# Token mixer with routed experts: stage boundaries in another order, experts of 192 as 128 + 64

**Profile.** How to read it: one execution, slowest core, us unless ns; L and a number is a source line. 1 busy time by engine, 2 the same in 40 slices (tenths; PEclk the granted TensorE clock), 3 DMA queues, 4 the chain that set the end, 5 groups by cost and what they waited for, 6 DMA issues and landing times. The chain is left out here.

```text
span 1825.0 us, 52175 instructions
## 1 busy us (share of the span) xinstructions
PE 1646.5 (90%) x17620; PEld 1535.2 (84%) x17620; DVE 1411.5 (77%) x4209; ACT 1024.1 (56%) x1941; POOL 976.0 (53%) x1287
## 2 busy tenths in 40 slices
PE   3899999928999999999999999639999999969998
PEld 3899999927888888888888888539999999958887
DVE  3788888834888888888888888647888888838888
ACT  2344434406777777777777777314554555525554
POOL 1588777731466566666666565625666666631110
PEclk9999999969999999999999999769999999979999
DMA  7777777640222222222222222267777777759996
GB/s 176 242 247 269 248 214 267 225 113 22 65 85 86 84 83 84 84 84 83 86 84 83 83 86 81 78 136 215 218 218 217 220 219 219 219 162 291 291 294 223
DMA packets 176781, 295.86 MB, mean 162 GB/s; under 512 B 44269, under 2 KB 127642, under 8 KB 176492
## 3 DMA queue, kind: packets, MB, share of 16 engines
q1 hardware_dynamic: 137580, 219.47, 41.4%
q0 software_dynamic: 27040, 60.66, 10.2%
q10 hardware_dynamic: 12000, 13.59, 2.2%
HBM read 194.46 MB, written 99.16 MB: 161 GB/s over the span
## 5 line engine op out<-in xcount | busy, mean ns | idle before, releaser
L140 PE MATMUL emb_ps<-w_tok_parts,pat_high 121*128 121x384 f32 x1176 | 339.1, 362 | 37.2 <-DVE pat_low L172 37.1
L978 POOL DMA_INDIRECT y_rows_dram<-y_x,dest_i x244 | 234.3, 960 | 177.6 <-DVE y_x L1049 136.8
L503 POOL DMA_INDIRECT slots_dram<-x,posi x256 | 255.0, 996 | 130.8 <-issue 130.8
L142 PE MATMUL emb_ps<-w_tok_parts,pat_low 121*128 121x192 f32 x1176 | 295.9, 252 | 0.0
L220 ACT ACTIVATE pat_high<-pat 121x1536 fp32r<-121x1536 f32 x98 | 145.9, 1489 | 200.0 <-DMA pat<-patches 196.8
L140 PEld LDWEIGHTS emb_ps<-w_tok_parts,pat_high 121*128 121x128 f32 x1176 | 222.7, 189 | 38.5 <-issue 34.7
L142 PEld LDWEIGHTS emb_ps<-w_tok_parts,pat_low 121*128 121x128 f32 x1176 | 226.6, 193 | 0.0
L172 DVE TENSOR_TENSOR pat_low<-pat,pat_high 121x1536 fp32r<-121x1536 f32 x98 | 172.3, 1758 | 30.7 <-ACT pat_high L220 27.8
L197 POOL TENSOR_TENSOR vare_one<-mv_one,eps 128x1 f32<-128x1 f32 x98 | 127.6, 1302 | 96.7 <-DVE mv_one L166 96.7
L1038 PE MATMUL yp_x<-w_x,hT_x 96*128 96x192 f32 x976 | 178.8, 326 | 0.1
L1080 ACT ACTIVATE xT_high_x<-tp_x 96x512 fp32r<-96x512 f32 x122 | 72.5, 594 | 173.6 <-PE tp_x L1019 173.6
(11 more groups left out here) (221 smaller groups left out, 4606.2 us busy)
## 6 DMA issues: line engine op xcount, KB each, us to landing
pat<-patches SPq DMA_DIRECT2D x98, 726.0 KB
w_x<-w_experts SPq DMA_DIRECT2D x122, 288.0 KB
x_x<-slots_dram SPq DMA_DIRECT2D x122, 194.0 KB, 2.6
y_c<-y_rows_dram SPq DMA_DIRECT2D x38, 576.0 KB, 6.6
h_sb<-seq_dram SPq DMA_DIRECT2D x64, 194.0 KB, 2.5
x_c<-x_dram POOLq DMA_DIRECT2D x38, 288.0 KB, 6.1
hs_c<-h_dram SPq DMA_DIRECT2D x38, 288.0 KB, 4.3
out_dram<-hs_c ACTq DMA_DIRECT2D x38, 288.0 KB, 4.1
```

The costliest lines, as they stand in the source:

```text
L140: pe.matmul(ps[i][:, :, :].rearrange("p a c -> p (a c)"), high[i][:, t, :], w_parts[:, t, :, :].rearrange("p a c -> p (a c)"), start=(t == ...
L142: last = pe.matmul(ps[i][:, 0, :], low[i][:, t, :], w_parts[:, t, 0, :], start=False, stop=(t == kt - 1))
L503: pool.indirect_dma_start(slots, bass.IndirectOffsetOnAxis(ap=posi[i % 2][:, n, t:t + 1], axis=0), x2[i][:, t, 0:ROW], None).then_inc(sent ...
L978: pool.indirect_dma_start(y_rows, bass.IndirectOffsetOnAxis(ap=dest_i[c % R][:, n:n + 1], axis=0), y[c % R][:, n, :], None).then_inc(y_st[ ...
```

**Timings so far.**

| | before |
|---|---|
| time, median of 3 runs (lowest to highest) | 1833.09 us (1828.41 to 1833.55) |
| the profiled execution: time, span | 1826.66 us, 1825.0 us |
| busy of the span: PE, DVE, ACT, POOL | 1646.5, 1411.5, 1024.1, 976.0 us |
| mean granted TensorE clock | 0.965 |
| PE busy in 200 to 380 us (embedding) | 176.85 of 180 us |
| PE busy in 380 to 420 us | 6.16 of 40 us |
| PE busy in 600 to 1000 us (attention) | 384.25 of 400 us |
| last indirect store of attention issued, first row load of the experts | 1196.38 us, 1210.63 us |

**Computes.**

```python
h = einsum('bnf,fd->bnd', patches, W)             # (64, 196, 1452) x (1452, 192), windows of 22 x 22 x 3
h = concatenate([h, txt], axis=1)                 # (64, 228, 192)
h = h + attention(layernorm(h))                   # 12 heads of 16, four token groups that share 8 tokens
x = layernorm(h).reshape(-1, 192)                 # 14592 tokens
shared = square(relu(x @ w_fc)) @ w_pr
scores = sigmoid(x @ router_w.T)                  # 8 experts
idx = top_k(scores + balance_bias, 2)
tw = scores[idx]; tw = tw / tw.sum()
routed = sum_k tw_k * (square(relu(x @ w1[idx_k])) @ w2[idx_k])   # w1, w2: 8 x 192 x 192
out = h + shared + routed
```

**Patch.** The first half of the patch weights is loaded and split ahead of the first chunk, the second half behind it; text and zero rows are loaded after the seventh chunk, and GpSimd stores the text rows in mid-stage. In attention the splitting of the projection weights waits for these weights alone, the constant tables are made after the first image's split, empty rows are built by GpSimd and stored by one DMA each from SyncE during images 6 to 13, and the tile list is made ahead of the last image's row numbers. The experts' weights are loaded and split once, into SBUF, and each tile copies its 640 columns from there. The routed stage handles 192 as 128 + 64, has no hardware loop, and shares its PSUM reads between VectorE and ScalarE. A chain of semaphores with a count each becomes one semaphore in four places.

```diff
             def load(k, i):
                 sp.dma_start(pat[i][:, :, :], patches[k * RING + i, :, :, :]).then_inc(pat_in[i], 16)
+                if isinstance(k, int) and k == i == 0:
+                    load_w(1)
+                if isinstance(k, int) and k == 0 and i == RING - 1:
+                    load_rest()
...
+            load_w(0)
             steps(sp, load)
-            for gg in range(2):
-                sp.dma_start(seq[:, 128 * gg + 126 - n_txt:128 * gg + 126, :], words[B * gg:B * gg + B, :, :]).then_inc(rest_out, 16)
...
+            def text():
+                finish(TXT_AT + 1, words, *all_)
+                for gg in range(2):
+                    pool.dma_start(seq[:, 128 * gg + 126 - n_txt:128 * gg + 126, :], words[B * gg:B * gg + B, :, :]).then_inc(words_out, 16)
...
         def zero_rows(eng, row, n, sent_):
-            eng.dma_start(to[:, :, 0:CH], zrow[:, :, :]).then_inc(sent_, 16)
-            eng.dma_start(to[:, :, CH:ROW], nobody[:, n, :, :]).then_inc(sent_, 16)
+            eng.dma_start(to, empty[:, n, :, :]).then_inc(sent_, 16)
...
+                if 6 <= s < 6 + E:
+                    zero_rows(sp, E * REGION + (s - 6) * SLOTS, E + s - 6, pad_sent)
+                if 16 <= s < 16 + E:
+                    sp.dma_start(up_raw[:, s - 16, :], w_up[s - 16, :, 0:256]).then_inc(experts_in, 16)
...
+                    sp.dma_start(w_down[:, s - 16, :, :], w_down_in[s - 16, :, :, :]).then_inc(experts_in, 16)
...
-            for e in range(E):
-                zero_rows(act, E * REGION + e * SLOTS, E + e, tail_st)
+            def split_weights():
+                act.wait_ge(qkv_in, 48)
...
+            act.wait_ge(experts_in, 80 * E)
+            for e in range(0, E, 2):
+                act.activation(experts_split[:, e:e + 2, 0:256], up_raw[:, e:e + 2, :], ACT.Copy).then_inc(experts_rounded, 1)
...
+                if b == B - 1:
+                    make_plan()
...
         # routed experts: SyncE
-                sp.dma_start(w[i][:, :, :, :], w_experts[bass.ds(e, 1), :, :, :, :].rearrange("o p w k n -> (o p) w k n"))\
+                sp.dma_start(w[t % R][:, :], experts_split[:, bass.ds(e, 1), :].rearrange("p o c -> p (o c)").bitcast(F32)).then_inc(w_in[t % R], 16)
...
         # TensorE
+            def up(t):
+                for n, (wp, xp) in enumerate(((a_high, xa), (a_low, xa), (a_high, xl), (b_high, xb), (b_low, xb[0:H, :]))):
+                    pe.matmul(hp[i][:, 0:SLOTS], wp, xp, start=(n == 0), stop=(n == 4))
+                for col, rows, first in ((384, slice(0, A), 0), (576, slice(0, H), SLOTS)):
+                    for n in range(I):
+                        last = pe.matmul(hp[i][H * n:H * n + H, SLOTS:SLOTS + 128], w[t % R][rows, col:col + H],
+                                         xT[i][rows, first + n * 128:first + (n + 1) * 128], start=(first == 0), stop=(first > 0))
...
+            def down(t):
+                expert[t] = pe.value_load(tile_i[0:1, 1, t:t + 1], min_val=0, max_val=E - 1)
+                pe.wait_ge(sq_done, t + 1)
+                wait(pe, y_first, t - 1)
+                wait(pe, y_second, t - 1)
+                for n in range(I):
+                    pe.matmul(yp[i][:, n, 0:CH], hT[i][:, n * 128:(n + 1) * 128], down_weights(t, slice(0, A), 0), start=True, stop=False)
+                pe.matmul(yp[i][:, 0, 0:CH], hT[i][0:H, SLOTS:SLOTS + 128], down_weights(t, slice(0, H), 1), start=False, stop=True)
+                last = pe.matmul(yp[i][:, 1, 0:CH], hT[i][H:128, SLOTS:SLOTS + 128], w[t % R][H:128, 448:SPLIT], start=False, stop=True)
...
         # VectorE, then ScalarE
+                dve.tensor_copy(y[t % R][:, 0, :], yp[t % 2][:, 0, 0:CH]).then_inc(y_first, 1)
+                    dve.tensor_tensor(xT_low[i][:, :], xT[i][:, 0:SLOTS], xT_high[i][:, 0:SLOTS], ALU.subtract)
...
+                    act.activation(y[(t - 1) % R][:, 1, :], yp[(t - 1) % 2][:, 1, 0:CH], ACT.Copy).then_inc(y_second, 1)
+                    act.activation(xT[i][:, :], tp[i][:, :], ACT.Copy)
+                    act.activation(xT_high[i][:, :], tp[i][:, :], ACT.Copy).then_inc(x_high, 1)
+                    act.activation(relu[i][:, :], hp[i][:, 0:SLOTS + 128], ACT.Relu).then_inc(relu_ev, 1)
```

More of the change, by code:

```diff
@@ L21 @@
 FULL = ROW + 2
+SPLIT = 640
 SEQ = CH + 2
@@ L124, in _ @@
                 store(rounds - 1, i)
-            sp.wait_ge(row_ready, TXT_AT + 1)
-            for gg in range(2):
-                sp.dma_start(seq[:, 128 * gg + 126 - n_txt:128 * gg + 126, :], words[B * gg:B * gg + B, :, :]).then_inc(rest_out, 16)
-            sp.wait_ge(rest_out, 48)
+            sp.wait_ge(rest_out, 16)
+            sp.wait_ge(words_out, 32)
             for i in range(RING):
@@ L172, in chunk, with split_w @@
                 dve.tensor_tensor(low[i][:, :, :], pat[i][:, :, :], high[i][:, :, :], ALU.subtract).then_inc(low_ready, 1)
+                if isinstance(k, int) and k == i == 0:
+                    split_w(1)
                 if not isinstance(k, int) or k * RING + i >= 2:
                     evacuate(k, i - 2)
+            def split_w(n):
+                dve.wait_ge(w_high, n + 1)
+                dve.tensor_tensor(w_parts[:, halves[n], 1, :], w[:, halves[n], :], w_parts[:, halves[n], 0, :], ALU.subtract).then_inc(w_ready, 1)
             dve.memset(zpad[:, :, :], 0.0).then_inc(zpad_set, 1)
-            for n, half in enumerate(halves):
-                dve.wait_ge(w_high, n + 1)
-                dve.tensor_tensor(w_parts[:, half, 1, :], w[:, half, :], w_parts[:, half, 0, :], ALU.subtract).then_inc(w_ready, 1)
+            split_w(0)
             def text():
@@ L210, in chunk @@
                     rows(k, i - 2)
-            steps(pool, chunk, lambda: finish(TXT_AT + 1, words, *all_))
+            def text():
+                finish(TXT_AT + 1, words, *all_)
+                pool.wait_ge(row_ready, TXT_AT + 1)
+                for gg in range(2):
+                    pool.dma_start(seq[:, 128 * gg + 126 - n_txt:128 * gg + 126, :], words[B * gg:B * gg + B, :, :]).then_inc(words_out, 16)
+            steps(pool, chunk, text)
             for i in (RING - 2, RING - 1):
@@ L220, in chunk, with round_w @@
                 act.activation(high[i][:, :, :], pat[i][:, :, :], ACT.Copy).then_inc(high_ready, 1)
-            for n, half in enumerate(halves):
+                if isinstance(k, int) and k == i == 0:
+                    round_w(1)
+            def round_w(n):
                 act.wait_ge(w_in[n], 16)
-                act.activation(w_parts[:, half, 0, :], w[:, half, :], ACT.Copy).then_inc(w_high, 1)
+                act.activation(w_parts[:, halves[n], 0, :], w[:, halves[n], :], ACT.Copy).then_inc(w_high, 1)
+            round_w(0)
             steps(act, chunk)
@@ L344, in attention_and_routing @@
         begun = sem("begun_a")
-        plan, pad_ready, pad_sent, tail_st = (sem(n) for n in ("plan", "pad_ready", "pad_sent", "tail_st"))
+        plan, pad_sent, empty_set = (sem(n) for n in ("plan", "pad_sent", "empty_set"))
         block = ctx.enter_context(nc.Block())
-        CONSTS = 23
-        CONST_IN = 16 * 10
+        CONSTS = 17
+        CONST_IN = 16 * 7
         ROUTE, PLACE = 7, 3
+        up_raw = sb("up_raw", [128, E, 256])
+        experts_in, experts_rounded = sem("experts_in"), sem("experts_rounded")
         def steps(eng, step):
@@ L356, in pad @@
         def pad(eng, experts):
-            eng.wait_ge(pad_ready, 1)
+            eng.wait_ge(plan, 1)
             for e in experts:
@@ L470, in _, with rsqrt @@
             last.then_inc(consts, 1)
-            def rsqrt(b, mv_, var_, rstd_, got, plus, done):
+            for tile, pattern in ((grid[:, :, :], [[0, E], [SLOTS, MOST]]), (tnum[:, :, :], [[1, NT], [0, E]])):
+                pool.iota(tile, pattern=pattern, base=0, channel_multiplier=0,
+                          allow_small_or_imprecise_dtypes=True).then_inc(tables_ready, 1)
+            def rsqrt(b, mv_, var_, rstd_, got, done):
                 pool.wait_ge(got, b + 1)
-                pool.tensor_tensor(var_[:, :], mv_[:, :, 1], eps[:, :], ALU.add).then_inc(plus, 1)
-                pool.wait_ge(plus, b + 1)
+                pool.tensor_tensor(var_[:, :], mv_[:, :, 1], eps[:, :], ALU.add).then_inc(done, 1)
+                pool.wait_ge(done, 2 * b + 1)
                 pool.tensor_tensor(rstd_[:, :], var_[:, :], mhalf[:, :], ALU.pow).then_inc(done, 1)
@@ L479, in step @@
                 s = 4 * k + c
+                if s in (2, 3):
+                    half = slice(E * (s - 2), E * (s - 1))
+                    pool.memset(empty[:, half, :, 0:CH], 0.0)
+                    pool.memset(empty[:, half, :, CH + 1], -1.0)
+                    pool.iota(empty[:, half, :, CH], pattern=[[SLOTS, E], [1, SLOTS // 128]], base=2 * T + E * (s - 2) * SLOTS,
+                              channel_multiplier=SLOTS // 128, allow_small_or_imprecise_dtypes=True).then_inc(empty_set, 1)
                 if is_image(k, c - 1):
```

(171 more changed lines are left out.)

228 lines of the change are left out of this document (88 added, 140 removed).

**Effect.** New time over old: 1.0066, so slower.

| | before | after |
|---|---|---|
| time, median of 20 runs | 1832.56 us | 1844.17 us |
| ratio after / before (95% interval) | | 1.0066 (1.0044 to 1.0088), slower |
| the profiled execution: time, span | 1826.66, 1825.0 us | 1847.13, 1845.5 us |
| embedding: first and last large product | 29.2, 376.4 us | 14.4, 383.8 us |
| attention's first row load; first projection | 390.1; 414.6 us | 389.9; 398.9 us |

The ratio is that of the means, without one run of after (1862.29 us) that counts as slow. The two spans differ by 20.5 us, the medians by 11.6. By the marks of the two traces, after gains 0.2 us up to attention's first load and 15.5 us from there to the first projection (24.5 to 9.0). It loses 2.7 us from the first projection to the last indirect store and gains 6.6 us from there to the experts' first load (14.2 to 7.6).

What follows compares the result with a forecast made beforehand. A routed tile was taken at 2.75 us, amid limits of 2.52 (GpSimd), 2.55 (DMA) and 2.85 us (TensorE with unhidden register load). Savings 51 + 14 + 21 + 7 = 93 us gave 1740 us, range 1695 to 1780.

Steps and rivals of the forecast that it cites:

- 17 instructions: Routed experts: TensorE's new tile has four second products (0.64 us) and thirteen others (1.56 us), about 2.2 us at full clock.
- the saving of 51 us: Routed experts: a tile falls from 3.17 us to 2.75 us, saving 0.42 us on each of 122 tiles.
- The register load in TensorE's stream: Routed experts: one register load for each tile, about 0.65 us, making the tile 2.85 us if nothing hides it.
- GpSimd's 2.52 us: Routed experts: GpSimd still issues two indirect stores a tile at 0.96 + 0.30 us each, a limit of 2.52 us.
- the DMA's 2.55 us a tile: Routed experts: DMA engines need 2.44 us a tile, about 2.55 us as the weight load grows from 288 to 320 KB.
- The earlier first product, 14 us: Embedding: first matmul at 13 to 15 us instead of 29.2, needing only half the weights and one chunk; saves 14 us.
- Attention's start with the text store, 21 us: Embedding's end and attention's start: without empty-row issues, tables ahead of them and the final text store, about 21 us go.
- the plan, 7 us: Boundaries: the earlier plan (tile list) and single padding stores should save 7 us.
- The chosen rival: Routed experts: register-load gaps hold TensorE at its lower clock; tile 5 us, time near 2014 us; chance of slower 0.05.

**Why the prediction was wrong.**

The forecast was 1740 us, faster by 93 us; measured were 1844.17 us, slower by 0.66%.

- **The step that failed: the new tile "has 17 instructions", about 2.2 us of TensorE work.** For before it counted second products in the trace, eight a tile, where the code has four calls; for after it counted calls, 17. An fp32 product appears in the trace as two instructions, and eight of the 17 calls are fp32 products (four first ones with 64 columns, four second ones). So the new tile has 25 instructions (4 transposes, 5 first products, 8 with 64 columns, 8 second), against 24 before. With all 25 at full size, one after another as the forecast reckoned, a tile measured 3.22 us, no less than the 3.16 us of before (1522 instructions in 200 us make 3.15; the forecast took 3.17): counted that way the saving of 51 us was never there.
- **The register load in TensorE's stream, priced at 0.65 us.** Wrong: with the second weights taken at a fixed address instead, and no such load, the kernel took 1848.74 us, no less than with it.
- **GpSimd's 2.52 us and the DMA's 2.55 us a tile.** Neither bound: GpSimd waited 1.23 us in the tile looked at, and the DMA share was 0.67.
- **The earlier first product, 14 us.** This step failed too. The first product came 14.8 us sooner, and the last came 7.4 us later; in six traces with the new embedding it stood at 377.8 to 383.8 us, in two with the embedding of before at 376.4 and 380.2 us. The early start met waits: behind its first product TensorE waited 16.7 us for split patches up to 125 us, against 7.9 us before. Between 15 and 125 us it did 563 instructions against 583, with the granted clock at 0.89 against 0.98, and between 270 and 330 us 392 against 424. Whether the loads of the patches or their splitting came late was not tested.
- **Attention's start with the text store, 21 us, and the plan, 7 us.** These held within 2 us. The first projection came 15.5 us sooner after attention's first load, and the end of the embedding, where the text store had stood, became 7.6 us shorter, so 23 us; the text store's part in that is read from the traces, not tested by itself. The step from the last scatter to the experts' first rows shrank by 6.6 us. With the embedding of before put back into the changed kernel it took 1854.13 us, so the whole new embedding is worth about 9 us.
- **The chosen rival, TensorE held at its lower clock.** It did not come: the granted clock was 1.00 in the routed stage. The change was slower by another way.

Of the four gains forecast, 51, 14, 21 and 7 us, the traces thus show a loss of 41, about nothing, 23 and 6.6: some 11 us slower in sum, and the medians say 11.6. So close an agreement is in part luck, as single traces differ by several us from one another.

**What to carry to other kernels.**

Count instructions on both sides in the same place: in the trace for before, and for after by how many the trace shows for each call of that type. Before splitting a width unevenly, write down the sequence of weight sizes on TensorE: here each change to, from or between products with 64 rows or columns showed a pause, changes among sizes of 96 showed none, and a product padded to full size was cheaper than a half-size one between two changes. If half-size products are used, let those of one size follow one another. A stage's earlier start is worth what its last instruction gains: here the first product came 14.8 us sooner and the last no sooner.

**What the runs showed of the hardware that was not expected.**

- A busy TensorE can hide pauses: both kernels show products for 200.00 of 200 us, and only the weight loads' busy time (139.32 against 197.81 us) and the idle time ahead of them tell the difference.
- Pairs of half-size products took about half the time of full-size ones, and a change of size took most of that away again. Four second products with 64 rows took 0.30 us two at a time with a product of the same size behind them, 0.53 us with a change of size behind them, and 0.65 us one at a time at 128 rows.
- Not every change of size shows a pause: 128x64 transposes among 128x128 ones had none, nor had products of 96x96 beside 96x128, while in the changed kernel's experts each change to, from or between products with 64 rows or columns had 0.13 to 0.23 us.
- A register load between products cost nothing measurable: 1848.74 us without it, 1844.17 us with it.
